# Row maxima copied by ScalarE into the query stack, and stacks read in longer runs

### What does this kernel compute?

```python
def heads(W, b):
    h = jnp.einsum('nsd,ed->nse', x, W) + b
    return h.reshape(N, S, H, DK).transpose(0, 2, 1, 3)
q, k, v = heads(Wq, bq), heads(Wk, bk), heads(Wv, bv)
att = jnp.einsum('nhsd,nhtd->nhst', q, k) * SCALE
att = jax.nn.softmax(att, axis=-1)
y = jnp.einsum('nhst,nhtd->nhsd', att, v)
...
x = x + _L0_attn_ref(_layernorm(x))   # attention, softmax
x = x + _L0_ffn_ref(_layernorm(x))
x = x + _L1_attn_ref(_layernorm(x))   # linear attention
x = x + _L1_ffn_ref(_layernorm(x))
```

### Which lines change?

The maxima rows move from partitions 48 to 51 of the stacks to 96 to 99, and the second half's rows of the stacks from 64 to 48. The transposes write their PSUM result on partitions 96 to 99, and ScalarE copies it from there to the same partitions of the query stack; the DMA between them, its buffer and its semaphores are gone. Heads are ordered so that a stack row reads 8 x 256 bf16 values (4 KB) in one run from DRAM, instead of eight runs of 512 bytes.

```diff
-MAX_ROWS = slice(ROWS, ROWS + 4)
+MAX_ROWS = slice(2 * ROWS, 2 * ROWS + 4)
...
-        parts_dram = nc.dram_tensor("qk_parts", (N, GROUPS, P, 2, S), BF16, kind="Internal").ap()
+        parts_dram = nc.dram_tensor("qk_parts", (N, 2, GROUPS, P, S), BF16, kind="Internal").ap()
...
-                    dst = parts_dram[n, slots[part], :, a, :].rearrange("g p s -> p g s")
+                    dst = parts_dram[n, a, slots[part]].rearrange("g p s -> p g s")
...
-                src = parts_dram[n].rearrange("g (d j h) a s -> a h (g d) j s", j=PAIRS, h=2)
+                src = parts_dram[n].rearrange("a g (h d j) s -> a h g d (j s)", j=PAIRS, h=2)
                 for half in range(2):
-                    rows = slice(half * HALF, half * HALF + ROWS)
+                    rows = slice(half * ROWS, (half + 1) * ROWS)
...
-            def send_max(g):
-
-                n, first = g // GROUPS_PER_SEQ, g % GROUPS_PER_SEQ * GROUP // 2
-                sp.wait_ge(maxT_done, g + 1)
-                sp.dma_start(q_stack[n][MAX_ROWS, first:first + GROUP // 2, :], neg_maxT[:, g, :]).then_inc(max_rows_in[g], 16)
...
             def send_max(g):
-                copy(neg_maxT[:, g, :], turn_max_bank[0:4, 0:S].bitcast(BF16), max_turned, g + 1, maxT_done)
+                n, first = g // GROUPS_PER_SEQ, g % GROUPS_PER_SEQ * GROUP // 2
+                if g % GROUPS_PER_SEQ == 0:
+                    act.wait_ge(set_by_pool[n], POOL_SETS[n])
+                copy(q_stack[n][MAX_ROWS, first:first + GROUP // 2, :].rearrange("p j s -> p (j s)"), turn_max_bank[MAX_ROWS, 0:S].bitcast(BF16),
+                     max_turned, g + 1, maxT_done)
...
                     if e % GROUP == 0:
-                        pe.wait_ge(max_rows_in[e // GROUP], 16)
+                        pe.wait_ge(maxT_done, e // GROUP + 1)
...
-                        ins = nc.tensor.transpose(bank[0:4, tile_of(TT * j + t)], neg_max_parts[:, g, t, j].rearrange("p h a -> p (h a)"),
+                        ins = nc.tensor.transpose(bank[MAX_ROWS, tile_of(TT * j + t)], neg_max_parts[:, g, t, j].rearrange("p h a -> p (h a)"),
...
-    qk_order = head.transpose(2, 0, 1).reshape(-1)
+    qk_order = head.transpose(1, 2, 0).reshape(-1)
...
-    head_mask = (np.arange(P)[:, None] % H == np.arange(H)).astype(np.float32)
+    own = np.arange(P)[:, None]
+    head_mask = (own % PAIRS * 2 + own // HALF == np.arange(H)).astype(np.float32)
```

More of the change, by code:

```diff
@@ L199, in two_layer_kernel @@
         neg_max_parts = sb("neg_max_parts", [P, n_groups, TT, GROUP // 2, 2, 2], BF16)
-        neg_maxT = sb("neg_maxT", [4, n_groups, GROUP // 2 * S], BF16)
         probs = sb("probs", [P, PROBS_RING, TT * S])
@@ L255, in two_layer_kernel @@
         set_by_dve = sem("set_by_dve")
-        max_rows_in = [sem(f"max_rows_in{g}") for g in range(n_groups)]
         v_pads = sem("v_pads")
@@ L388, in store @@
                 sp.dma_start(out[n], x4[n][:, :, :]).then_inc(out_done, 16)
-            run_plan(stages={"split": split, "stack": stack, "send_max": send_max, "out": store})
+            run_plan(stages={"split": split, "stack": stack, "out": store})
             sp.wait_ge(out_done, 16 * N)
```

### Where does the old version spend its time?

The page is one execution under the profiler, slowest core; times in us unless marked ns, Lnnn a source line. Parts: engine busy times, 40 slices in busy tenths (PEclk is TensorE's granted clock), DMA queues, the critical chain, the costliest instruction groups (busy, mean ns, idle before and its releaser), DMA issues.

```text
span 85.2 us, 2139 instructions; the slowest of 8 cores (84.2 to 85.2 us)
## 1 busy us (share of the span) xinstructions
PE 76.4 (90%) x593; PEld 50.7 (60%) x593; DVE 56.4 (66%) x181; ACT 41.8 (49%) x96; POOL 31.2 (37%) x54
## 2 busy tenths in 40 slices
PE   2999799899999989999998899999999799696970
PEld 1334498577798565555443456454788477594870
DVE  3245979794700898997887707347746989886770
ACT  0601388944100378757777395894234336502510
POOL 5433698990000000189999950342000342000000
PEclk9999999999999999999999999999999999999999
DMA  0889989996999900000000000000000000001001
GB/s 0 186 244 281 288 287 209 196 186 140 171 157 133 145 11 10 0 2 4 2 10 0 2 0 2 0 12 0 0 0 0 0 0 8 4 4 62 0 0 62
DMA packets 7883, 5.99 MB, mean 70 GB/s; under 512 B 520, under 2 KB 7336, under 8 KB 7864
## 3 DMA queue, kind: packets, MB, share of 16 engines
q1 hardware_dynamic: 7584, 5.52, 32.5%
q10 hardware_dynamic: 288, 0.34, 1.7%
HBM read 3.99 MB, written 1.84 MB: 68 GB/s over the span
## 4 chain that ended last, share of the span: by engine, by line
PE 66%; DVE 16%; issue 7%; DMA 3%; POOL 2%; ACT 1%; DVEq 1%; ACTq 0%; POOLq 0%
PE pv_bank L968 11%; PE score_bank L927 8%; PE max_bank L913 7%; PE max_bank L912 7%; PE score_bank L991 5%; DMA x_sb<-x 3%; PE max_bank L830 3%; PE turn_max_bank L953 3%; DVE neg_max L690 2%; PE max_bank L1084 2%; PE max_bank L1029 2%; POOL rstd_a L418 2%; DVE rest L662 1%; PE score_bank L1076 1%; PE score_bank L869 1%
## 5 line engine op out<-in xcount | busy, mean ns | idle before, releaser
L690 DVE TENSOR_REDUCE neg_max<-max_bank 128x2 f32<-128x512 f32 x32 | 21.3, 686 | 8.7 <-PE max_bank L913 6.3
L573 ACT ACTIVATE probs<-score_bank 128x512 f32<-128x512 f32 x32 | 17.9, 593 | 7.2 <-PE score_bank L927 7.1
L927 PE MATMUL score_bank<-q_stack,k_stack 128*128 128x256 bf16 x64 | 13.5, 273 | 0.1
L913 PE MATMUL max_bank<-k_stack,q_stack 128*128 128x256 bf16 x44 | 10.2, 275 | 0.1
L968 PE MATMUL pv_bank<-probs,v_hat 128*32 128x256 f32 x128 | 10.0, 390 | 0.1
L912 PE MATMUL max_bank<-k_masked,q_direct 128*128 128x256 f32 x40 | 9.5, 384 | 0.4 <-DVE neg_max L690 0.4
L912 PEld LDWEIGHTS max_bank<-k_masked,q_direct 128*128 128x128 f32 x40 | 7.4, 190 | 1.8 <-issue 0.8
L976 PE MATMUL max_bank<-blank 128*128 128x512 bf16 x15 | 6.3, 597 | 1.6 <-DVE blank L612 1.6
L508 ACT ACTIVATE neg_maxT<-turn_max_bank 4x512 bf16<-4x512 bf16 x8 | 4.6, 574 | 6.2 <-PE turn_max_bank L953 6.2
L927 PEld LDWEIGHTS score_bank<-q_stack,k_stack 128*128 128x128 bf16 x64 | 5.8, 98 | 2.5 <-issue 1.8
L913 PEld LDWEIGHTS max_bank<-k_stack,q_stack 128*128 128x128 bf16 x44 | 4.1, 97 | 4.5 <-issue 3.7
(11 more groups left out here) (228 smaller groups left out, 168.4 us busy)
## 6 DMA issues: line engine op xcount, KB each, us to landing
w_sb<-w SPq DMA_DIRECT2D x1, 904.0 KB, 8.9
qk_parts<-parts SPq DMA_DIRECT2D x4, 192.0 KB, 3.7
k_stack<-qk_parts SPq DMA_DIRECT2D x4, 192.0 KB
q_stack<-qk_parts SPq DMA_DIRECT2D x4, 192.0 KB
w_sb<-w SPq DMA_DIRECT2D x1, 512.0 KB, 6.7
qk_parts<-parts SPq DMA_DIRECT2D x4, 128.0 KB, 3.7
w_sb<-w ACTq DMA_DIRECT2D x1, 266.0 KB, 4.7
x_sb<-x SPq DMA_DIRECT2D x2, 128.0 KB, 3.5
```

What stands on the lines that cost most here:

```text
L573: nc.scalar.activation(probs[:, e % PROBS_RING, :], score_bank[e % RING][:, :], ACT.Exp, scale=SCALE).then_inc(exp_done, 1)
L690: nc.vector.tensor_reduce(neg_max[:, m // GROUP, :, m % GROUP], max_bank[m % RING][:, :].rearrange("p (t s) -> p t s", t=TT), AX.X, ALU.ma ...
L913: return nc.tensor.matmul(out_cols, q_stack[n][:, j, tile_of(t)], k_stack[n][:, half, j, :], start=True, stop=True)
L927: return nc.tensor.matmul(score_bank[e % RING][:, tile_of(t, S)], k_stack[n][:, half, j, tile_of(t)], q_stack[n][:, j, :], start=True, sto ...
```

### What were the times without the change?

| what | before |
|---|---|
| time, median of 3 runs (lowest to highest) | 86.9 us (86.75 to 87.08) |
| profiled execution: its time, span of its slowest core | 86.73 us, 85.2 us |
| busy, share of the span: PE, DVE, ACT, POOL | 90%, 66%, 49%, 37% |
| packets of all DMA queues; under 2 KB | 7883; 7336 |
| ScalarE copies of the maxima (L508, 4x512) | 8, 574 ns each |
| share of the chain that ended last: PE L927, L913, L953, L991 on score_bank | 8%, 7%, 3%, 5% |

### Did it help?

The edit cost 1.9% of the run time.

The changed kernel is slower. Against the kernel before on the same chip the ratio of the times is 1.0186 (95% interval 1.0125 to 1.0246): 86.99 us before, so about 88.6 us (86.99 x 1.0186), 1.6 us more. Executions in which a die or single cores ran at a lower clock than in others of the same kernel are left out of every ratio (of the change's four, those of 91.88 and 95.99 us), and where no others exist the text says which cores are compared. The profiled execution took 88.38 us. Its cores span 84.9 to 86.8 us, where those of before span 84.2 to 85.2; the granted clock is full on the slowest core.

What follows compares the result with a forecast made beforehand. The prediction took TensorE to bound the kernel where the change acts. Its terms summed as 86.9 - 0.1 + 0.0 = 86.8 us, with 86.4 to 87.2 us expected 8 times in 10.

Steps and rivals of the forecast that it cites:

- TensorE bounds the stretch, and no transfer ends a wait there: Score and maximum matmuls: 0.1 us of idle time each, so neither stack reads nor maxima transfers end a TensorE wait.
- The reads of sequence 0 land near 25 us, before the first stack head at 27.58: Stack reads before the change: sequence 0's estimated landed near 25 us, the first L913 matmul at 27.58 us following the fill.
- Reads in runs of 4 KB will land sooner, and what they save falls behind the fill: Stack reads: landing sooner, perhaps by several us, but hidden behind the fill products; gain on the path 0.0 to 0.1 us.
- The transfer of the maxima was hidden by 8 us: Group 0's maxima: transfer issued at 21.08 us, first score at 29.80 us, so the removed DMA was already hidden.
- The copy only goes to another place: ScalarE's copy of the maxima: stays with the same shapes, only its destination changes; the sum adds 0.0 us.
- One more semaphore test costs nothing: ScalarE: one more semaphore test, twice, costs nothing that can be seen.
- The slower rival: transposes on partitions 96 to 99 pipeline worse: Maxima transposes: 0.04 us more for each of 32 on TensorE's chain, 1.3 us, giving 88.1 us; chance of slower 0.14.

### Why was the prediction wrong?

The prediction said 86.8 us, no change, with 86.4 to 87.2 us as its range; the change is 1.9% slower (interval 1.3 to 2.5%), about 88.6 us.

**The main cause** is that the new reads of the stacks use 6 of the 16 DMA engines and so land too late for TensorE. The old read went over 48 rows in DRAM as its outermost dimension; the new one goes over 6 groups, then 8 rows of 4 KB. The profile's DMA share (the packets' time over that of 16 engines) falls from 1.24 to 0.39 with it, 6 of 16. Six 4 KB packets in flight, each 0.168 us, can move 6 x 4096 / 0.168 = 146 KB a us, that is 146 GB/s. From 3 us after the issue to the landing the new reads moved 142 GB/s (median of the cores), the old ones, with up to 19 packets of 512 bytes in flight, 160: the longer runs did not make up for the engines lost. They also started later (61 GB/s in the third us after the issue, 184 before, when packets of the writes ahead were still in it). From issue to landing the first stack took 9.5 us in place of 8.3 (median of the cores), where it had been only 1.0 to 2.1 us ahead of its first matmul, and TensorE waited for the stacks on six of eight cores, up to 1.4 us. With the new reads alone, the maxima still sent by DMA, the reads moved 136 GB/s, six cores waited, and the kernel took 88.32 us (one undisturbed execution) beside 87.16. With nothing in that kernel changed but the walk, 8 entries outermost and the same 4 KB runs, they moved 168 GB/s, the ratio to before is 1.0009 (0.9934 to 1.0083), and no core waits for a stack. These reads start late too (102 GB/s in the third us), so the late start is not what makes TensorE wait. The Trainium skill, "DMA: Bandwidth & Descriptors", section "Why a DMA increments its semaphore by 16 and not by 1", says that a transfer uses the largest number of engines up to 16 that divides the slowest dimension of both sides: 16 for 48 rows, 6 for 6 groups, 8 for 8 (the stack's side has 48 rows each time). The packets in flight in the new reads, 6.1 and, walked the other way, 7.3 to 8.1, agree, and so do the steps in which one read raises its semaphore: 16 before, 7 in the change, 9 walked the other way, the last two one more than 6 and 8.

**A second cause**, smaller: ScalarE's copy into the stack starts 0.41 us after the second group's transposes, where it took 0.10 us before, and no longer overlaps the instruction behind it. An unrelated copy behind it (of a small operand, fbv) comes late, and TensorE waits 0.5 to 0.6 us for that on every core. Where a core also waits for the second sequence's stack afterwards, the two waits overlap in part; with the unrelated copy moved ahead, that wait is gone, and the kernel is still 1.5% slower (0.3 to 2.7%). The two cores of the changed kernel that wait for no stack end 0.54 and 0.62 us later than a middle core of before.

The steps of the prediction, one by one:

- *TensorE bounds the stretch, and no transfer ends a wait there.* So read the profiled core, and it was right for that core. But its margin was small: the second sequence's stack landed at 29.1 to 31.6 us on the eight cores, and core 0 of the kernel before already waited 0.6 us for it.
- *The reads of sequence 0 land near 25 us, before the first stack head at 27.58.* Right: 24.9 to 26.1 us.
- *Reads in runs of 4 KB will land sooner, and what they save falls behind the fill.* This step failed, and it is the main one. It took longer runs for a faster transfer and left out how many engines a transfer is spread over. They landed 1.2 us later from their issue, and there were only 1.0 to 2.1 us to lose before the first stack matmul. The term of 0 to -0.1 us was in truth about +1.2 us with the reads alone.
- *The transfer of the maxima was hidden by 8 us.* It was hidden: no wait on it goes away, and its removal gains nothing. But 8 us is the time from its issue to its use. On the eight cores the first group's rows landed 3.1 to 4.2 us ahead of their use, the second group's 0.7 to 1.2.
- *The copy only goes to another place.* The size was right (590 ns each, 574 before), the start was not: the second group's copy came 0.3 us later, at a spot where TensorE's wait hung on what came behind it. This term, put at 0.0, cost the second cause's 0.5 us.
- *One more semaphore test costs nothing.* Nothing contradicts it: with the unrelated copy moved ahead, the one core that waited neither for it nor for a stack ended 0.07 us from before.
- *The slower rival: transposes on partitions 96 to 99 pipeline worse.* It did not happen: four take 0.39 us on either side. With the transposes back on partitions 0 to 3, the kernel that moves the maxima alone took 90.58 us, and 90.62 with them on 96 to 99.

The time of the kernel with the maxima alone, 90.62 us, is more than that of the whole change, so the two parts don't add. In it a small VectorE step of 0.16 us meets a GpSimd step that holds it for 2.7 us, and four cores then run some 3 us at the lower clock. GpSimd's series is released by VectorE's abs_sum. What the change loses, it loses ahead of that, and VectorE's step then starts some 0.4 us ahead of GpSimd's on all eight cores, as before. With the maxima alone 0.25 us falls behind it, and only VectorE's step moves, to 0.12 to 0.16 us ahead of GpSimd's. Why it falls there was not isolated. So mending the reads does not mend the change: with the reads of the whole change walked with 8 entries outermost no core waits for a stack, but on the die at full clock the two steps meet, and its cores that keep that clock span 86.9 to 87.3 us.

### What carries over to other kernels?

When the shape of a DMA changes, look at its outermost dimension on both sides before the length of its runs: runs of 4 KB on 6 engines moved 142 GB/s where runs of 512 bytes on 16 moved 160 (179 into the same stack rows), and landed later. Read the margin of a transfer on all cores, from its landing to its first use, and not from the idle time of one core. And run the parts of a change apart, but don't add their times: a quarter of a microsecond lost behind the point that starts another engine's series can set the two engines against each other further on, where a longer delay ahead of it moves both and costs only itself.

### What did the runs show of the hardware that was not expected?

- 4 KB packets took 0.16 to 0.17 us with 6 in flight and 0.17 to 0.20 us with up to 8; the 512-byte packets of before took 0.05 to 0.07 us with 10 to 19 in flight. (All cores, 24 to 34 us.) So 4 KB runs on 8 engines were about as fast as 512-byte runs on 16: 168 and 160 GB/s with the maxima sent by DMA, 181 and 179 with the stack rows and the copy of the change (medians of the cores).
- The 4 KB reads, on 6 engines or 8, came into motion slowly: their first packet began 1.5 to 2.1 us after the issue, and the third us moved 61 and 102 GB/s. Why is open.
- A ScalarE copy of 4x512 from PSUM into partitions 96 to 99 of the query stack started 0.41 us after its transposes and overlapped neither neighbour. The first group's copy started 0.10 us after its transposes (20.01 + 0.39, then 20.50), into the same rows: the delay is not there in every copy, and why is open.
- A VectorE step of 0.16 us took 2.64 to 2.68 us beside GpSimd's, though it started 0.12 to 0.16 us before it, and ended only with the second of two GpSimd instructions.
- With the maxima alone, after a stretch in which TensorE was busy for 0.94 of 2.00 us (core 0), the granted clock fell to 0.50 on four cores and stayed at 1.00 on four others with the same 1.7 us wait; what sets them apart the runs don't show.
